# Mamba stage of an eight-row token tower: spreading dt and dt·u over the state groups by DMA reads instead of TensorE products, with decays in PSUM and the B products shared by GpSimd and VectorE

### What is the reference?

```python
dt, Bs, Cs = jnp.split(x_dbl, [DTR, DTR + NS], axis=-1)
dt = jax.nn.softplus(dt @ dt_proj_w.T + dt_proj_b)
A = -jnp.exp(A_log)
dA = jnp.exp(dt[..., None] * A)
dBu = dt[..., None] * Bs[:, :, None, :] * xi[..., None]
...
def step(h, inp):
    a, bu, c = inp
    h = a * h + bu
    y = jnp.einsum('bdn,bn->bd', h, c)
    return (h, y)
...
y = jnp.moveaxis(ys, 0, 1) + xi * D_ssm
y = y * jax.nn.silu(z)
```

### What was edited?

The spreading products, their constant and the three-part split of dt and dt·u are gone. dt and dt·u are written to DRAM in fp32, and for each group SP issues one DMA for each, which reads the 8 rows (2 KB each) 16 times over into a 128x512 SBUF tile; dA and dX are rings of four such tiles. ScalarE reads dA and writes the decay into one of the two pC banks; the scan reads the decay from PSUM and the product from SBUF. The product of dX and Br is made by GpSimd for odd groups and VectorE for even ones. The order of partitions within a group becomes (state, channel) instead of (channel, state), with the weights laid out to match. The read of KS, where one DMA repeated its source, becomes six plain ones, the counters of the router are merged, and all ORDER strings are new. The strings other than SP's are left out below.

```diff
@@ -33,6 +33,7 @@
 N_ITEMS = 25001
+RA, RX = 4, 4
 
@@ -64,19 +65,19 @@
     "qkv_done": 1, "qk_full": 1, "qk_hi": 1, "qk_r": 1, "qk_mid": 1, "qk_lo": 1, "v_ready": 1,
-    "parts_out": 32, "stack_in": 96, "s1_done": 16, "max_done": 16, "max_split": 4, "max_turned": 1, "max_in": 1,
+    "parts_out": 32, "stack_in": 144, "s1_done": 16, "max_done": 16, "max_split": 4, "max_turned": 1, "max_in": 1,
     "s2_done": 16, "exp_done": 16, "pv_done": NT, "o_ready": 1, "den_done": 1, "rec_ready": 1, "rec_spread": 1, "o_bf": 1,
     "wo_done": 1, "h1_ready": 1,
-    "lg0_done": 1, "lg0_in": 1, "top0": NT, "idx0": NT, "r0": 8, "e0": 1, "mask0": 1, "mp0": 4, "mt0_done": 1, "mt0_in": 1, "mbc0_done": 2, "mbc0_in": 2,
-    "lg1_done": 1, "lg1_in": 1, "top1": NT, "idx1": NT, "r1": 8, "e1": 1, "mask1": 1, "mp1": 4, "mt1_done": 1, "mt1_in": 1, "mbc1_done": 4, "mbc1_in": 4,
+    "lg0_done": 1, "lg0_in": 1, "r0": 2 * NT + 8, "e0": 1, "mask0": 1, "mp0": 4, "mt0_done": 1, "mt0_in": 1, "mbc0_done": 2, "mbc0_in": 2,
+    "lg1_done": 1, "lg1_in": 1, "r1": 2 * NT + 8, "e1": 1, "mask1": 1, "mp1": 4, "mt1_done": 1, "mt1_in": 1, "mbc1_done": 4, "mbc1_in": 4,
     "hid0_done": 9, "gelu0": 18, "w2_0_done": 9, "y0": 9, "acc0": 8,
     "in_done": 1, "xi_ready": 1, "sz_ready": 1, "conv": 4, "u_ready": 1, "xdt_done": 1, "xb_done": 1, "xc_done": 1, "dtl_ready": 1,
     "br_ready": 1, "cr_ready": 1, "dtp_done": 1, "sp_abs": 1, "sp_exp": 1, "sp_relu": 1, "sp_u1": 1, "sp_ln": 1, "sp_r": 1, "sp_t": 1,
-    "dt_ready": 1, "dx_ready": 1, "d_hi": 2, "d_r": 2, "d_mid": 2, "d_lo": 2, "dparts_out": 16, "dstack_in": 16,
-    "dt_spread": GROUPS, "dx_spread": GROUPS, "da_ready": GROUPS, "dbu_ready": GROUPS, "scanned": GROUPS,
+    "dt_ready": 1, "dx_ready": 1, "dt_out": 16, "dx_out": 16,
+    **{f"dt_in{i}": 16 * GROUPS // RA for i in range(RA)}, **{f"dx_in{i}": 16 * GROUPS // RX for i in range(RX)}, "da_ready": GROUPS, "dbu_ready": GROUPS // 2, "dbu_pool": GROUPS // 2, "scanned": GROUPS,
     "hc_ready": GROUPS, "y_sum": 1, "y2": 2, "out_done": 1, "s_ready": 1, "yln": 1,
@@ -89,7 +90,7 @@
           + [f"{step}0_{e}" for e in range(1, 9) for step in ("up", "down")]),
-    "C": (["ln3a", "ln3b", "ln3c", "inproj", "conv", "xproj", "dtproj", "softplus", "dsplit"]
+    "C": (["ln3a", "ln3b", "ln3c", "inproj", "conv", "xproj", "dtproj", "softplus"]
           + [f"grp_{k}" for k in range(GROUPS)] + ["ysum", "yout"]),
@@ -115,53 +116,52 @@
...
     "SP": (
-        "AAAACCAAAACCDAACCAADCCAADCCAADCCDCCDCCDD"
+        "AAAACCCEECCCCEEEECCEECECAECEACCEECECCEECCAACCCEEECCCCEEECECCEECCEECECECECECECCADACCCEEEECCCCEECECCEE"
+        "CECECECECECECCECAADCCCEECCCCEEEECECCECECEECECECECECCECAADCCCEEECCCCEEECECECCECEECECECCEECECCAADCEEEE"
+        "CCCCCCEECECECECECECCEECECECECCDCCCEEEECCCCEECECECECCEECCEECCEECCECDCCCEECCCCEEEECECECECECECECECCEECE"
+        "CCDD"
@@ -174,7 +174,7 @@
     qk_scr = nc.dram_tensor("qk_scr", (2, 3, 64, S), bf16, kind="Internal").ap()
-    d_scr = nc.dram_tensor("d_scr", (2, 3, 128, S), bf16, kind="Internal").ap()
+    d_scr = nc.dram_tensor("d_scr", (2, 128, S), fp32, kind="Internal").ap()
 
@@ -269,14 +268,12 @@
         cv, sp, dd = (hc[:, 2 * i:2 * i + 2, :] for i in range(3))
-        dp = hc[:, 6:9, :].rearrange("p k c -> p (k c)").bitcast(bf16).rearrange("p (i t c) -> p i t c", i=2, t=3)
         u = sb("u", [128, S])
         dtl = sb("dtl", [128, S])
         Br = sb("Br", [128, S])
         Cr = sb("Cr", [128, S])
-        dd_r = cv
-        T = sb("T", [128, 2, 4 * S], bf16)
-        dA = sb("dA", [128, 4, S])
+        dA = sb("dA", [128, RA, S])
+        dX = sb("dX", [128, RX, S])
         hst = sb("hst", [128, 2, S])
@@ -294,11 +291,8 @@
 
-        def dt_banks(b):
-            return [C0, B0] if b == LAST else [C0]
-
-        def dx_banks(b):
-            return [C1, D0] if b == 0 else [C1, B1] if b == LAST else [C1, T0]
+        def pool_multiplies(k):
+            return k % 2 == 1
 
@@ -377,16 +371,32 @@
                     sp_.dma_start(QS[lo:hi, :, :].rearrange("p h c -> p (h c)"), qrow[0:hi - lo]).then_inc(sem["stack_in"], 16)
-                for lo, p, times in ((0, 0, 3), (48, 1, 2), (80, 2, 1)):
-                    src = flat[1, p:p + 1].to_broadcast([times, DH, NH * S]) if times > 1 else flat[1, p]
-                    sp_.dma_start(KS[lo:lo + DH * times, :, :].rearrange("p h c -> p (h c)"), src).then_inc(sem["stack_in"], 16)
-
-            def dsplit(b):
-                sp_.wait_ge(sem["d_lo"], nth("d_lo", b))
-                sp_.dma_start(d_scr.rearrange("i p r c -> r (i p) c"), dp.rearrange("r i p c -> r (i p) c")).then_inc(sem["dparts_out"], 16)
-                yield
-                sp_.wait_ge(sem["dparts_out"], nth("dparts_out", b))
-                sp_.dma_start(T[0:96, :, :], d_scr.rearrange("i p (j r) c -> (p j) i (r c)", r=4)).then_inc(sem["dstack_in"], 16)
+                for lo, p in ((0, 0), (16, 0), (32, 0), (48, 1), (64, 1), (80, 2)):
+                    sp_.dma_start(KS[lo:lo + DH, :, :].rearrange("p h c -> p (h c)"), flat[1, p]).then_inc(sem["stack_in"], 16)
+
+            def spread(i, k):
+
+                return (d_scr[i].rearrange("(q a j) c -> a q j c", q=4, a=4)[k // 4, k % 4].unsqueeze(0).to_broadcast([NS, 8, S]))
+
+            def softplus(b):
+                for i, v in enumerate(("dt", "dx")):
+                    sp_.wait_ge(sem[v + "_ready"], nth(v + "_ready", b))
+                    sp_.dma_start(d_scr[i], dd[:, i, :]).then_inc(sem[v + "_out"], 16)
+                    yield
+
+            def decay(b, k):
+                if k == 0:
+                    sp_.wait_ge(sem["dt_out"], nth("dt_out", b))
+                if k >= RA:
+                    sp_.wait_ge(sem["da_ready"], nth("da_ready", b, k - RA + 1))
+                sp_.dma_start(dA[:, k % RA, :], spread(0, k)).then_inc(sem[f"dt_in{k % RA}"], 16)
+
+            def grp(b, k):
+                if k == 0:
+                    sp_.wait_ge(sem["dx_out"], nth("dx_out", b))
+                if k >= RX:
+                    sp_.wait_ge(sem["scanned"], nth("scanned", b, k - RX + 1))
+                sp_.dma_start(dX[:, k % RX, :], spread(1, k)).then_inc(sem[f"dx_in{k % RX}"], 16)
 
@@ -470,7 +477,21 @@
 
+            def dbu(b, k):
+                if k < 2:
+                    g.wait_ge(sem["br_ready"], nth("br_ready", b))
+                g.wait_ge(sem[f"dx_in{k % RX}"], nth(f"dx_in{k % RX}", b, 16 * (k // RX) + 16))
+                g.tensor_tensor(dX[:, k % RX, :], dX[:, k % RX, :], Br[:, :], ALU.mult).then_inc(sem["dbu_pool"], 1)
+
             def grp(b, k):
+                if k == 0:
+                    for i in range(2):
+                        if pool_multiplies(i):
+                            dbu(b, i)
+                            yield
+                if k + 2 < GROUPS and pool_multiplies(k + 2):
+                    dbu(b, k + 2)
+                    yield
                 g.wait_ge(sem["scanned"], nth("scanned", b, k + 1))
...
@@ -624,22 +645,14 @@
 
-            def dsplit(b):
-                for i, ready in ((0, "dt_ready"), (1, "dx_ready")):
-                    yield
-                    a.wait_ge(sem[ready], nth(ready, b))
-                    act(dp[:, i, 0, :], dd[:, i, :], ACT.Copy).then_inc(sem["d_hi"], 1)
-                for i in range(2):
-                    yield
-                    a.wait_ge(sem["d_r"], nth("d_r", b, i + 1))
-                    act(dp[:, i, 1, :], dd_r[:, i, :], ACT.Copy).then_inc(sem["d_mid"], 1)
-
             def decay(b, k):
                 exps()
-                a.wait_ge(sem["dt_spread"], nth("dt_spread", b, k + 1))
-                if k >= 4:
-                    a.wait_ge(sem["scanned"], nth("scanned", b, k - 3))
-                act(dA[:, k % 4, :], dt_banks(b)[k % len(dt_banks(b))], ACT.Exp, scale=a_neg[:, k:k + 1]).then_inc(sem["da_ready"], 1)
+                a.wait_ge(sem[f"dt_in{k % RA}"], nth(f"dt_in{k % RA}", b, 16 * (k // RA) + 16))
+                if k == 0:
+                    a.wait_ge(sem["cr_ready"], nth("cr_ready", b))
+                if k >= 2:
+                    a.wait_ge(sem["scanned"], nth("scanned", b, k - 1))
+                act(pC[:, k % 2, :], dA[:, k % RA, :], ACT.Exp, scale=a_neg[:, k:k + 1]).then_inc(sem["da_ready"], 1)
 
...
@@ -697,7 +710,7 @@
                 for r in range(4):
-                    link(v.tensor_reduce(sel_y[:, r, r::4], ident[:, :].rearrange("p (j n) -> p j n", n=NS), AX.X, ALU.add))
+                    link(v.tensor_reduce(sel_y[:, r, 8 * r:8 * r + 8], ident[:, :].rearrange("p (n j) -> p j n", n=NS), AX.X, ALU.add))
                 v.wait_ge(s_ae, 1)
...
@@ -827,19 +841,18 @@
                     for t in range(NT):
-                        v.max(top[:, n, t, :], lgn[:, t, :]).then_inc(sem[f"top{n}"], 1)
-                    yield
-                    v.wait_ge(sem[f"top{n}"], nth(f"top{n}", b))
+                        v.max(top[:, n, t, :], lgn[:, t, :]).then_inc(sem[r], 1)
+                    yield
```

(90 more changed lines are left out.)

67 lines of the change are left out of this document (21 added, 46 removed).

### What did one profiled run look like?

One profiled execution on the slowest core, in us unless ns is written; L12 is line 12 of the kernel. 1 busy time (PEld: TensorE's weight loads), 2 busy tenths in 40 slices (PEclk: granted clock), 3 DMA queues, 4 the chain that ended last, 5 costly groups with the idle time before them and its releaser, 6 DMA issues.

```text
span 1042.1 us, 13951 instructions
## 1 busy us (share of the span) xinstructions
PE 824.0 (79%) x5114; PEld 386.9 (37%) x5152; DVE 640.7 (61%) x1461; ACT 616.1 (59%) x955; POOL 365.3 (35%) x376
## 2 busy tenths in 40 slices
PE   3479978777888898889888988898889876657556
PEld 1233523333543354344533444343434431232132
DVE  4252443893586767786778676776775467358421
ACT  1115456675577857886687576846784756548112
POOL 6202220451225522562256213531353136107302
PEclk9988888899999999999899998998999788969656
DMA  4101202200120012001200111020100200020000
GB/s 151 42 16 14 48 10 61 58 1 1 31 78 11 6 46 62 13 1 52 61 13 1 52 34 28 1 52 31 31 1 7 61 1 1 6 60 1 6 0 5
DMA packets 19740, 30.07 MB, mean 29 GB/s; under 512 B 6104, under 2 KB 15832, under 8 KB 19544
## 3 DMA queue, kind: packets, MB, share of 16 engines
q1 hardware_dynamic: 18136, 26.69, 8.9%
q0 software_dynamic: 1536, 2.49, 1.7%
HBM read 18.69 MB, written 10.49 MB: 28 GB/s over the span
## 4 chain that ended last, share of the span: by engine, by line
PE 51%; ACT 21%; DVE 15%; issue 6%; POOL 3%; DMA 2%; SPq 1%; another core or an unknown queue 0%; POOLq 0%; DVEq 0%; ACTq 0%
ACT L501 6%; PE pB L1242 5%; PE pB L1251 5%; DVE hst L948 4%; PE pD L1337 4%; ACT dA L642 4%; ACT P L561 3%; ACT hid L568 3%; PE pC L1302 2%; PE pD L1345 2%; PE pA L1143 2%; DVE nmax L782 2%; POOL ln_rs L444 2%; PE pA L1151 2%; PE pA L1123 2%
## 5 line engine op out<-in xcount | busy, mean ns | idle before, releaser
L479 POOL TENSOR_TENSOR hc<-hst,Cr 128x512 f32<-128x512 f32 x128 | 163.6, 1282 | 132.8 <-DVE hst L948 132.6
L501 ACT ACT_TABLE_LOAD x114 | 146.3, 1283 | 2.7 <-PEq L1444 0.7
L444 POOL TENSOR_TENSOR ln_rs<-ln_ve,neg_half 128x4 f32<-128x4 f32 x56 | 60.2, 1076 | 249.0 <-DVE ln_ve L714 228.1
L568 ACT ACTIVATE hid<-pB,wts 128x512 f32<-128x512 f32 x128 | 80.9, 684 | 52.1 <-PE pB L1242 51.8
L471 POOL TENSOR_TENSOR acc<-acc,ye 128x256 f32<-128x256 f32 x56 | 42.4, 757 | 168.4 <-DVE ye L885 167.7
L782 DVE TENSOR_REDUCE nmax<-pA 128x1 f32<-128x512 f32 x128 | 84.3, 682 | 25.5 <-PE pA L1123 25.2
L642 ACT ACTIVATE dA<-pC,a_neg 128x512 f32<-128x512 f32 x120 | 82.7, 690 | 23.5 <-PE pC L1281 17.2
L561 ACT ACTIVATE P<-pA 128x512 f32<-128x512 f32 x118 | 70.7, 599 | 38.6 <-PE pA L1143 27.3
L1251 PE MATMUL pB<-hid,wts 128*64 128x256 f32 x512 | 74.1, 413 | 12.6 <-ACT hid L568 11.5
L1242 PE MATMUL pB<-x,wts 64*128 64x256 f32 x512 | 78.0, 426 | 6.0 <-DVE ye L885 4.2
L948 DVE TENSOR_TENSOR_SCAN hst<-dA,pC 128x512 f32<-128x512 f32 x64 | 77.5, 1211 | 3.5 <-ACT dA L642 3.4
(11 more groups left out here) (290 smaller groups left out, 1565.3 us busy)
## 6 DMA issues: line engine op xcount, KB each, us to landing
d_scr<-hc SPq DMA_DIRECT2D x8, 768.0 KB, 3.7
T<-d_scr SPq DMA_DIRECT2D x8, 768.0 KB, 5.3
wts<-in_weights SPq DMA_DIRECT2D x1, 3184.0 KB, 10.3
qk_scr<-P SPq DMA_DIRECT2D x16, 192.0 KB, 2.8
QS<-qk_scr SPq DMA_DIRECT2D x8, 192.0 KB
KS<-qk_scr SPq DMA_DIRECT2D x8, 192.0 KB
QS<-qk_scr SPq DMA_DIRECT2D x8, 128.0 KB
KS<-qk_scr SPq DMA_DIRECT2D x8, 128.0 KB
```

The costliest lines, as they stand in the source:

```text
L444: g.tensor_tensor(ln_rs[:, n, :], ln_ve[:, n, :], neg_half[:, :], ALU.pow).then_inc(sem[side + "_rstd"], 1)
L479: g.tensor_tensor(hc[:, k, :], hst[:, k % 2, :], Cr[:, :], ALU.mult).then_inc(sem["hc_ready"], 1)
L501: nc.scalar.preload_act_table_set(name)
L568: act(hid_of(b, e)[:, ch, :].rearrange("p (x c) -> p x c", x=2), expert_pairs(b)[e % len(expert_pairs(b))][:, :, HALF * ch:HALF * ch + HAL ...
```

### How long did it take before?

| what | value |
|---|---|
| median of 3 runs | 1044.33 us (1042.43 to 1046.13) |
| the profiled execution | 1044.03 us, span 1042.1 us, granted TensorE clock 0.904 |
| TensorE products busy | 824.0 us (79%) |
| VectorE busy | 640.7 us (61%) |
| ScalarE busy | 616.1 us (59%) |
| GpSimd busy | 365.3 us (35%) |
| chain that ended last, by engine | PE 51%, ACT 21%, DVE 15%, issue 6%, POOL 3%, DMA 2% |
| DMA | 30.07 MB, mean 29 GB/s |

### What was expected?

The prediction took TensorE to bound the kernel mid-span (87% busy). Gains of 49 us in seven rows and 15 us in the last gave 1044 - 64 = 980 us, range 935 to 1035.

### Faster or slower?

Change in run time: -3.9%.

| | before | after |
|---|---|---|
| median | 1043.96 us (4 runs) | 1003.76 us (4 runs, 1000.25 to 1004.75) |
| ratio, with its 95% interval | | 0.9607 [0.9578, 0.9637] |
| span of the profiled execution | 1042.1 us | 1002.5 us |
| granted TensorE clock, mean of the span | 0.904 | 0.857 |
| TensorE products busy | 824.0 us | 777.1 us |

The account below looks back on a forecast made before the run.

Parts of the forecast that it names:

- step 3: Seven rows: 7 of 13 us a row come back, 49 us; last row: split's chain and mutual waits go, 15 us.
- Step 1: TensorE: 256 spreading products of 0.405 us each go, 104 us in all or 13 us a row.
- Step 2: TensorE's clock: less busy, it might be granted a lower one, as 0.72 in the late window; smaller gain, unsized.
- Step 4: Products by Br: VectorE loses 64 of 0.697 us (45 us) to GpSimd, which gains 82 us at 1.282 each.
- Step 5: Scans: GpSimd, 1.92 us a group against VectorE's 1.56, sets their pace at about 31 us a row.
- Step 6: Repeated DMA reads: at 288 GB/s a group's two need 1.8 us, just under GpSimd's pace; ring of four covers landing.
- The strongest way to a slower kernel: Repeated reads slow or late in the SP queue, 4 us or more a group: about 1070 us; slower 0.13.

Follow-up runs that it names:

- reduced kernels: Kernel before with only dt's and dt·u's first bf16 part, a row's first spreading products, no TensorE waits for decays and scans: 1075.54 us old order, 1085.96 new.

### Why the forecast held in direction and missed in size

The forecast was 980 us (935 to 1035), by 64 us less; the kernel took 1003.8 us, 40 less. The direction and the range held. The sum behind it had terms of the wrong size at nearly every step.

**The main cause of the outcome.** In one execution of each kernel, 39.6 us less, three stretches share the gain. From the first write of dt to DRAM (row 0) to the last (row 7) it is 17.0 us, before that write 16.5, behind the last 6.1.

In the seven rows the main cause, as far as the runs show it, is the work taken off TensorE and the share of the products by Br given to GpSimd, in the setting of the new kernel. Bf16 work of the amount of the spreading products, given back to TensorE in the new kernel, took that stretch from 731.4 back to 748.4 us, the old kernel's own, and the kernel from 1003.8 to 1030.2 us. All products by Br given back to VectorE took the kernel to 1019.3 us and that stretch to 757.7 (in an execution 7.7 us over the median). With both given back it took 1037.0 us, a ratio of 0.997 [0.994, 1.000] to the old kernel, against 0.9607 for the change. That the total comes so near to the old time is in part chance: the seven rows were then 8.6 us longer than in the old kernel, the start 7.5 and the end 10.6 us shorter. The work given back was dearer than what the change took away. The doubled products stand in attention's chain, and 9.7 us of their price fall before the first write, where the old kernel had no spreading product. VectorE's products by Br took 117 us where the old kernel's took 89. So the size of each share is not shown, only that the two are enough for the 17 us.

The early 16.5 us have other causes: by the traces some 4 us are the plain reads of KS, some 4 the missing split, and the rest, some 8, the order of steps (step 3). The last 6.1 us were not isolated.

In the old kernel the relief of TensorE by itself gave nothing: with 231 of the 256 spreading products narrowed to 32 columns, the time rose to 1053.3 us (ratio 1.014), and with these products and TensorE's waits for decays and scans left out it was 1043.5 us (ratio 1.000). There TensorE's idle time ahead of attention's second score products, waiting for ScalarE's exponentials, grew from 20.4 to 30.1 us in the first and 44.1 us in the second of these kernels. So TensorE's relief pays only together with what else changed. Products by Br on GpSimd in the old kernel, the plain reads of KS alone, and the new order on a kernel with a fast scan and plain reads were not tried.

**Luck in the range.** Both gains in the forecast's sum were far too large (49 us in seven rows for 17, 15 at the end for 6), and 16.5 us came from a place that it had at nothing. Without them the kernel would have taken some 1020 us, still in the range of 935 to 1035 but at its slow end. That the miss is only 24 us is luck.

**Step 1: "256 products of 0.405 us, 104 us off TensorE".** Mis-sized, by almost two. Products of 128x512 bf16 that stand back to back last 0.38 us in the trace but start 0.22 us apart, so 256 of them fill 56 us. The duration of a row is that of one product from start to end, and the next one overlaps it. The old kernel's spreading products did so too: at 423.07 and 423.29 us two of them start 0.22 us apart, 0.38 us each. The Trainium skill, "TensorE: Matmul & The Clock Gate", section "Back-to-back issue gap", gives about 216 ns as the isolated gap of a product of 512 columns at the full clock; the trace's 0.22 us agrees. It gives about 131 ns for a stream of weight loads and products; the products here, each with its weight load, did not reach that.

**Step 2: "the clock may fall; that would make the gain smaller".** Named as a side risk, and left out of the sum. It happened: the granted clock, a mean between the levels of 1.2 and 2.4 GHz, fell from 0.904 to 0.857 over the span, and from 0.98 to 0.87 between 400 and 550 us. TensorE's busy time fell by 46.9 us in place of 104. Of the 57 us missing, 48 are step 1's, since 256 starts of 0.22 us fill only 56; some 9 are left for the clock and for records missing from the traces. In the old kernel the narrowed spreading products show it without any other change: between 200 and 300 us, where TensorE had been busy for 79.5% of the time, the clock went from 0.98 to 0.79. Over the span attention's products with P went from 657 to 891 ns, and TensorE's busy time hardly fell (824.0 us with 38 of 5152 records missing, and 823.1 with all). Work doubled elsewhere in the new kernel brought the clock up to 0.889. How much of the missing gain is the clock's was not isolated, as no run held the clock and took the work away.

**Step 3: "7 of 13 us a row, 49 us for seven rows; 15 us in the last".** Measured from the first write of dt to DRAM to the last, seven rows gave 17.0 us, 2.4 a row, and the rest to the end 6.1 us. In turn 16.5 us came where the forecast had nothing, before the first write of row 0. No spreading product stands there, and the traces give the parts. The six plain reads of KS landed 2.12 us after the last was issued; the old three, two of which repeat their source, took 6.76, so the first score product started at 54.9 us instead of 59.2: 4.3 us. The split stood between dt and the write: in the old kernel dt was ready at 168.1 us and written at 172.2, in the new one both are at 155.7: 4.1 us. That leaves some 8 us for the order of steps, and a pair of reduced kernels with the same instructions in the old and the new order had their first write at 180.1 and 172.6 us, 7.5 apart. These parts are rough, as two kernels that differ from the old one only behind this write had it at 169.3 and 171.1 us. Leaving the split out of the old kernel moved its time by nothing (ratio 0.9999), but that kernel cleared more memory at its start and began its first score product 6.8 us later.

Over the whole span the reads of KS are a rival that was not tested. In the old kernel they stand in two rows of the chain that ended last, with 6.8 and 7.6 us, in the new one in two with 2.1 and 3.3. In the reduced kernel with the new order and the old reads they stand in seven, 51.8 us together. With plain reads of 2.1 to 3.3 us that would be 29 to 37 us less on that chain, an estimate from these rows. So the new order may well need the plain reads, and the comparison of the reduced kernels (1075.5 us in the old order, 1086.0 in the new) says little against it.

**Step 4: "VectorE gives away 45 us of products".** It gave away 14: its products by Br went from 89.2 us (128 at 0.697) to 75.0 us (64 at 1.173). With all 128 on VectorE they took 117.4 us, 0.920 each. In the old kernel one operand lay in PSUM, in the new one both lie in SBUF. The scan tells the same: with the decay in PSUM it stays at 1.21 us, and in a kernel where both its inputs lay in SBUF it took 1.56 us. So the decays in PSUM, which the forecast did not price, kept some 45 us of VectorE's time from being added (128 scans at 0.35 us, an estimate from that kernel). GpSimd pays too: its product with Cr went from 1282 to 1395 ns. The Trainium skill, "SBUF — State Buffer", section "Who interferes with whom", says that a VectorE instruction with two SBUF inputs contends with a GpSimd instruction that reads SBUF. The traces agree: two-SBUF products ran from 0.66 to 4.2 us, while the old ones with one input in PSUM kept to 0.68 to 0.70.

**Step 5: "GpSimd sets the pace of the scans, 1.92 us a group".** It does set it in the late rows, at more than that. The timeline of the new kernel at 836 us (start, duration, engine and operation; in brackets the idle time before and what ended it):

```profile
836.18 1.25 POOL L484 TENSOR_TENSOR dX<-dX,Br 128x512 f32<-128x512 f32 x1
836.34 1.22 DVE L954 TENSOR_TENSOR_SCAN hst<-pC,dX 128x512 f32<-128x512 f32 x1 [0.80 <-POOL hc L500]
...
837.40 1.26 POOL L500 TENSOR_TENSOR hc<-hst,Cr 128x512 f32<-128x512 f32 x1
837.48 0.46 DVE L997 SCALAR_TENSOR_TENSOR yeb<-pD,wts,mbc 128x256 f32<-128x256 f32 x1
837.86 1.35 DVE L938 TENSOR_TENSOR dX<-dX,Br 128x512 f32<-128x512 f32 x1
...
838.62 1.16 POOL L508 TENSOR_TENSOR accb<-accb,yeb 128x256 f32<-128x256 f32 x1
...
839.13 1.21 DVE L954 TENSOR_TENSOR_SCAN hst<-pC,dX 128x512 f32<-128x512 f32 x1
839.75 1.25 POOL L500 TENSOR_TENSOR hc<-hst,Cr 128x512 f32<-128x512 f32 x1
...
840.97 1.26 POOL L484 TENSOR_TENSOR dX<-dX,Br 128x512 f32<-128x512 f32 x1
```

The left-out lines are those of other engines. GpSimd has no gap between 836.18 and 840.97 us, the two groups' period of 4.8 us: a product by Br, two by Cr, and one sum of the experts (accb). That sum of 128x256 takes 1.16 us while VectorE's product runs beside it. The scan at 836.34 waited 0.80 us for GpSimd. So a group takes 2.4 us, and in the last row the first and the last scan start 38.5 us apart, 35.5 in the old kernel. The forecast counted only the three products of 128x512 for two groups and left out what else stands in GpSimd's queue.

**Step 6: "the reads run at 288 GB/s and land in time".** Nearly right. They ran at 263 GB/s and landed in 4.2 to 4.4 us where 2.8 had been assumed. With 96 of every 128 reads cut to a quarter the kernel took 997.0 us, ratio 0.9572 [0.9511, 0.9632] against 0.9607 [0.9578, 0.9637]; by the medians that is 7 us, by the ratios 4, and the intervals overlap. The strongest way to a slower kernel, reads at 4 us a group, did not come.

### What carries over to other kernels?

Price work taken from TensorE by the distance between the starts of two neighbouring products, not by the duration in the row, and reckon with a lower granted clock when work is taken from a busy TensorE: in one kernel here the clock fell from 0.904 to 0.851 with 231 products narrowed, and nothing was gained. When data moves from PSUM to SBUF, look at each instruction that reads it: with two SBUF inputs beside a working GpSimd a product went from 0.70 to 1.17 us and a scan from 1.21 to 1.56, so keep one input in PSUM. Work whose removal gives nothing in the old kernel can still cost 26 us when as much of it is put into the new one, so put parts back into the new kernel as well, one by one and together, and compare stretches of the span and not only the total: here both parts together gave back the old time, but not in the places where the change had saved it. Small edits that ride along count too, as the plain reads of KS did.

### What did the runs show of the hardware that was not expected?

- Less work made TensorE hardly less busy: with 231 products cut from 512 to 32 columns it was busy for 823.1 us instead of 824.0 (this with 38 of 5152 records missing), at a clock of 0.851 instead of 0.904.
- VectorE's product of two SBUF operands ranged from 0.66 to 4.2 us within one execution; with one operand in PSUM all were within 0.68 to 0.70 us.
- A DMA that reads 8 rows of 2 KB sixteen times over moves 256 KB, with 263 GB/s for its queue (288 in the old kernel), and lands in 4.2 to 4.4 us; at a quarter of the columns it landed in 2.3 us.
- Reads that repeat their source two or three times were slow: three such DMAs for KS (192, 128 and 64 KB, the last without a repeat) had landed 6.8 to 8.1 us after the last was issued, six plain ones of the same bytes 2.1 to 3.3 us after. While they ran, 17% of the sixteen DMA engines' time was in use (53 to 59 us), with plain reads 39% (51 to 55 us).
